# One block of keys for both query halves, scores as 64-row matmuls, and single spread and turn banks

### Which function is being tuned?

```python
def step(s, rkvw):                                   # layer 0, over time
    r_t, k_t, v_t, w_t = rkvw
    a = k_t[..., :, None] * v_t[..., None, :]
    out = jnp.einsum('bhi,bhij->bhj', r_t, u * a + s)
    return (a + w_t[..., :, None] * s, out)
...
q = hidden_state @ Wq + bq                           # layer 1
k = encoder_hidden_state @ Wk + bk
v = encoder_hidden_state @ Wv + bv
q = q.reshape(b, l, KVH, GROUPS, HD).transpose(0, 2, 3, 1, 4)
k = k.reshape(b, s, KVH, HD).transpose(0, 2, 1, 3)
v = v.reshape(b, s, KVH, HD).transpose(0, 2, 1, 3)
scores = jnp.einsum('bkgld,bksd->bkgls', q, k) / sqrt(HD) + mask
out = jnp.einsum('bkgls,bksd->bkgld', softmax(scores), v)
x = layernorm(out @ Wo + bo + hidden_state)
```

### What was edited?

- Keys: before, the key weights were repeated into 256 output channels, in two blocks of 128 (`KEY` of two banks), and expanded into `kd[:, 2, ...]`, four operations on VectorE and four on ScalarE. Now the weights give one block of 128 channels, expanded by four operations on ScalarE. The four on VectorE are gone, and one of the two key products.
- Queries: their channels are put in another order; `qd` has 2 instead of 4 masked copies for each block, so 4 ScalarE operations instead of 8.
- Scores: before, each of the 16 steps had two matmuls over 128 rows and 256 columns. Now each second step has four, each over 64 rows (the lower or the upper 64 partitions) and 256 columns, for two steps together. The lower and the upper half write two banks; the pair of banks alternates by sequence, (1, 2) and (3, 4).
- Banks: the spread of values has one bank instead of two, and so has the turn of the probabilities; each waits for its reader of the step before.
- The tail of `part_two`: one key product, which waits for all but the last two mask additions instead of for all of them.
- The start: the row vectors (`rowt`) are loaded later, under a semaphore of their own, and ScalarE executes a small tanh before anything else. The first column of states is made for 8 steps ahead instead of 4 (`NA`).

```diff
-NA = 4
+NA = 8
...
-        qd = sb("qd", [P, 2, GB, GR, L])
-        kd = sb("kd", [P, 2, GB, 4, L])
+        qd = sb("qd", [P, 2, GB, GH, L])
+        kd = sb("kd", [P, GB, 4, L])
...
-        VR, SCB, PTB, OB, RO = (0, 1), (2, 3), (4, 5), 6, 7
+        VR, SCB, PTB, OB, RO = 0, ((1, 2), (3, 4)), 5, 6, 7
...
-            sp.dma_start(rowt[:, :], rows.rearrange("(a n) -> a n", a=1).to_broadcast([P, NROW])).then_inc(ld_v, 16)
...
+            sp.dma_start(rowt[:, :], rows.rearrange("(a n) -> a n", a=1).to_broadcast([P, NROW])).then_inc(ld_r, 16)
...
-                eng.activation(PTs[:, t % 2, :, :], b(PTB[t % 2], "time"), ACT.Copy).then_inc(a_pt, 1)
+                eng.activation(PTs[:, t % 2, :, :], b(PTB, "time"), ACT.Copy).then_inc(a_pt, 1)
...
                     for i in range(4):
-                        eng.activation(kd[:, 1, :, i, :], b(KEY[1], "time"), ACT.Identity, bias=kbi[:, 1, i:i + 1],
+                        eng.activation(kd[:, :, i, :], b(KEY, "time"), ACT.Identity, bias=kbi[:, i:i + 1],
                                        scale=mk[:, M_K + i:M_K + i + 1]).then_inc(a_kd, 1)
...
-                        for i in range(GR):
+                        for i in range(GH):
                             eng.activation(qd[:, h, :, i, :], b(QB[h], "time"), ACT.Identity, bias=qbi[:, h, i:i + 1],
...
             act.wait_ge(d_const, NCONSTS)
+            eng.activation(warm[:, :], mhalf[:, :], ACT.Tanh)
             norm(0, 0, xn, xt)
...
-                eng.tensor_tensor(sc[:, t % 2, :, :], b(SCB[t % 2], "time"),
+                eng.tensor_tensor(sc[:, t % 2, :, :], b(SCB[t // 2 % 2][t % 2], "time"),
...
-                    dve.wait_ge(p_s, c * NST)
-                    dve.wait_ge(p_K, c * 2 + 1)
-                    for i in range(4):
-                        eng.tensor_scalar(kd[:, 0, :, i, :], b(KEY[0], "time"), mk[:, M_K + i:M_K + i + 1], kbi[:, 0, i:i + 1],
-                                          MUL, ADD).then_inc(d_kd, 1)
...
                 if t == 0:
                     pe.wait_ge(d_g2, g * 2 + 2)
-                elif t == 1:
-                    pe.wait_ge(d_uv, g * 2 + 1)
                 else:
-                    pe.wait_ge(d_a, g * NST + t - 1)
+                    pe.wait_ge(d_a, g * NST + t)
...
-                mm(b(t % 2), one[:, j % 2, :], vst[h][0:NPART * PQ, j // 2, :], start=True, stop=True).then_inc(p_vr, 1)
+                mm(b(VR), one[:, j % 2, :], vst[h][0:NPART * PQ, j // 2, :], start=True, stop=True).then_inc(p_vr, 1)
...
-            def scores(g, t, r):
-                bb, h = divmod(t, 2)
...
-                    pe.wait_ge(a_qd, g * 8 + 4)
-                    pe.wait_ge(d_kd, g * 4 + 4)
+                    pe.wait_ge(a_qd, g * 4 + 4)
                     pe.wait_ge(a_kd, g * 4 + 4)
-                if t == 1:
-                    pe.wait_ge(a_qd, g * 8 + 8)
-                if t >= 2:
-                    pe.wait_ge(d_ms, g * NST + t - 1)
-                for i in range(2):
-                    m = mm(bank[SCB[t % 2]][:, 256 * i:256 * i + 256], qd[:, h, bb, 2 * i:2 * i + 2, :].rearrange("p g l -> p (g l)"),
-                           kd[:, h, bb, :, :].rearrange("p k s -> p (k s)"), start=True, stop=True)
-                m.then_inc(p_s, 1)
+                if bb >= 2:
+                    pe.wait_ge(d_ms, g * NST + 2 * bb - 2)
+                for c in range(2):
+                    for n in range(2):
+                        at = slice(n * L, n * L + L)
+                        m = mm(bank[SCB[bb % 2][n]][:, 256 * c:256 * c + 256], qd[at, c, bb, :, :].rearrange("p g l -> p (g l)"),
+                               kd[at, bb, :, :].rearrange("p k s -> p (k s)"), start=True, stop=True)
+                        if c == 1:
+                            m.then_inc(p_s, 1)
...
             def turn_probs(g, t):
                 pe.wait_ge(a_ex, g * NST + t + 1)
-                if t >= 2:
-                    pe.wait_ge(a_pt, g * NST + t - 1)
+                if t >= 1:
+                    pe.wait_ge(a_pt, g * NST + t)
...
-            def keys(g, h, a):
+            def keys(g, a):
...
-                    pe.wait_ge(d_ms, (a + 1) * NST)
-                channels(b(KEY[h], "time"), lambda kh: W("K", kh, h * P, P), lambda kh: ct[:, kh, :, :], p_K)
+                    pe.wait_ge(d_ms, a * NST + NST - 2)
+                channels(b(KEY, "time"), lambda kh: W("K", kh), lambda kh: ct[:, kh, :, :], p_K)
...
-                        if a is not None:
-                            scores(a, t, r)
+                        if a is not None and t % 2 == 0:
+                            scores(a, t // 2, r)
                     elif r is not None:
                         if t == NST:
-                            turn_input(r + 1)
-                        else:
-                            keys(r, t - NST - 1, a)
+                            turn_input(r + 1, a)
+                        elif t == NST + 1:
+                            keys(r, a)
```

More of the change, by code:

```diff
@@ L25 @@
 WEIGHTS = [("w1", 5 * DM), ("td1", DD), ("Wv", E), ("Wk", E), ("Wr", E), ("Wg", E), ("Wo", E), ("Wfk", E),
-           ("Wfr", E), ("Wfv", E), ("Q", E), ("K", E), ("V", KVH * S), ("O", E)]
+           ("Wfr", E), ("Wfv", E), ("Q", E), ("K", P), ("V", KVH * S), ("O", E)]
 W_AT, W_ALL = {}, 0
@@ L46 @@
 NPART, PQ = 3, 32
-NA = 4
-M_G, M_K, NMASK = 0, 4, 8
-NCONSTS, NSET = 7, 8
+NA = 8
+M_G, M_K, NMASK = 0, 2, 6
+GH = GR // 2
+NCONSTS, NSET = 7, 7
 NROW = 3 * E + KVH * S
@@ L76, in xattn_kernel @@
         rowt = sb("rowt", [P, NROW])
-        qsc = sb("qsc", [P, GR])
-        qbi = sb("qbi", [P, 2, GR])
-        kbi = sb("kbi", [P, 2, 4])
+        qsc = sb("qsc", [P, GH])
+        qbi = sb("qbi", [P, 2, GH])
+        kbi = sb("kbi", [P, 4])
         onef = sb("onef", [NPART * PQ, 2, P])
@@ L85, in xattn_kernel @@
         minus = sb("minus", [P, NT])
+        warm = sb("warm", [P, NT])
         epst = [sb(f"epst{k}", [P, NT]) for k in range(3)]
@@ L171, in xattn_kernel @@
         KEY, XA, H1, TD1, TD2, VB, KB, RB, GTB, UB = (
-            (2, 3), (0, 1), (0, 1), 2, (3, 0), (1, 2), (3, 0), (1, 2), (3, 0), (1, 2))
+            2, (0, 1), (0, 1), 2, (3, 0), (1, 2), (3, 0), (1, 2), (3, 0), (1, 2))
         VAL, OTB, VAR, W1B, RGB, SPR, WOB, XB, FKB, FRB, FVB, HTB, QB = (
             6, (4, 5), 7, (4, 5), 7, (6, 7), (4, 5), (6, 7), (4, 5), (6, 7), (4, 5), (6, 7), (4, 5))
-        VR, SCB, PTB, OB, RO = (0, 1), (2, 3), (4, 5), 6, 7
+        VR, SCB, PTB, OB, RO = 0, ((1, 2), (3, 4)), 5, 6, 7
         XXX = [(1, 0), (2, 0), (0, 0), (3, 0), (1, 1), (0, 1), (2, 1), (3, 1), (4, 0), (4, 1)]
@@ L185, in sem @@
             return es.enter_context(nc.semaphore(n))
-        ld_x, ld_c, ld_s, ld_m, ld_w, ld_w2, ld_wm, ld_cn, ld_id, ld_one, ld_v, st_out = map(
-            sem, "ld_x ld_c ld_s ld_m ld_w ld_w2 ld_wm ld_cn ld_id ld_one ld_v st_out".split())
+        ld_x, ld_c, ld_s, ld_m, ld_w, ld_w2, ld_wm, ld_cn, ld_id, ld_one, ld_v, ld_r, st_out = map(
+            sem, "ld_x ld_c ld_s ld_m ld_w ld_w2 ld_wm ld_cn ld_id ld_one ld_v ld_r st_out".split())
         d_const, d_set, d_one = sem("d_const"), sem("d_set"), sem("d_one")
@@ L207, in xattn_kernel @@
         (p_var, d_vs, d_vi, a_sd, p_rg, a_rg, p_sp, d_t1, d_t2, d_og, p_wo, d_x1, d_mixc, p_fk, a_rk, a_kk, p_fr, a_tr, p_fv, d_y1,
-         d_hid, q_hb, p_hT, a_hT, ld_h, p_q, a_qd, p_K, d_kd, a_kd, p_V, d_V) = map(sem, (
+         d_hid, q_hb, p_hT, a_hT, ld_h, p_q, a_qd, p_K, a_kd, p_V, d_V) = map(sem, (
              "p_var d_vs d_vi a_sd p_rg a_rg p_sp d_t1 d_t2 d_og p_wo d_x1 d_mixc p_fk a_rk a_kk p_fr a_tr p_fv d_y1 "
-             "d_hid q_hb p_hT a_hT ld_h p_q a_qd p_K d_kd a_kd p_V d_V").split())
+             "d_hid q_hb p_hT a_hT ld_h p_q a_qd p_K a_kd p_V d_V").split())
         (p_s, d_ms, d_mx, q_dx, a_ex, p_pt, a_pt, p_av, d_ri2, d_on, p_ot, a_ot, p_w1, d_x3, q_fg, q_fb) = map(sem, (
@@ L269, in _ @@
             load_s(1)
-            sp.wait_ge(p_K, 2)
+            sp.wait_ge(p_K, 1)
             sp.wait_ge(p_V, 1)
@@ L286, in _ @@
                 store(g - 2)
-                sp.wait_ge(p_K, g * 2)
+                sp.wait_ge(p_K, g)
                 sp.wait_ge(p_V, g)
@@ L398, in _ @@
             rstd(0, 0)
-            pool.wait_ge(ld_v, 64)
+            pool.wait_ge(ld_v, 48)
             part_one(0, None, None)
             part_two(0, None)
+            pool.wait_ge(ld_r, 16)
             part_one(1, 0, None)
@@ L529, in part_one @@
                     act.wait_ge(p_s, c * NST)
-                    act.wait_ge(p_K, c * 2 + 2)
+                    act.wait_ge(p_K, c + 1)
                     for i in range(4):
-                        eng.activation(kd[:, 1, :, i, :], b(KEY[1], "time"), ACT.Identity, bias=kbi[:, 1, i:i + 1],
+                        eng.activation(kd[:, :, i, :], b(KEY, "time"), ACT.Identity, bias=kbi[:, i:i + 1],
                                        scale=mk[:, M_K + i:M_K + i + 1]).then_inc(a_kd, 1)
@@ L693, in recur @@
```

(59 more changed lines are left out.)

### What did one profiled run look like?

One profiled execution on the slowest core, in us unless ns is written; L12 is line 12 of the kernel. 1 busy time (PEld: TensorE's weight loads), 2 busy tenths in 40 slices (PEclk: granted clock), 3 DMA queues, 4 the chain that ended last, 5 costly groups with the idle time before them and its releaser, 6 DMA issues. The chain is left out here.

```text
span 614.8 us, 7260 instructions
## 1 busy us (share of the span) xinstructions
PE 530.0 (86%) x2168; PEld 323.2 (53%) x2168; DVE 406.8 (66%) x750; ACT 234.3 (38%) x425; POOL 244.0 (40%) x256
## 2 busy tenths in 40 slices
PE   1898779999899999899899998899899997678973
PEld 0233225436466765455467673455567674257972
DVE  3436995982699947853999836854999726426741
ACT  3032022355434435174434433274334322365531
POOL 1133551233366620546566600545666500254442
PEclk9979788799999999799999978899999978699986
DMA  9401001001000011012000100012000001000000
GB/s 326 149 1 52 0 5 68 2 13 38 1 0 2 1 58 34 1 28 93 1 1 1 56 2 34 1 39 81 0 1 0 18 0 35 0 35 0 2 1 34
DMA packets 9745, 18.63 MB, mean 30 GB/s; under 512 B 1712, under 2 KB 6128, under 8 KB 9712
## 3 DMA queue, kind: packets, MB, share of 16 engines
q1 hardware_dynamic: 8624, 14.85, 7.3%
q10 hardware_dynamic: 1088, 3.41, 1.5%
HBM read 13.01 MB, written 2.10 MB: 25 GB/s over the span
## 5 line engine op out<-in xcount | busy, mean ns | idle before, releaser
L349 POOL TENSOR_TENSOR pr<-Sr,rT 128x512 f32<-128x512 f32 x64 | 81.3, 1271 | 108.6 <-DVE Sr L703 108.6
L703 DVE TENSOR_TENSOR_SCAN Sr<-wS,aS 128x512 f32<-128x512 f32 x64 | 89.4, 1397 | 7.5 <-DVE aS L694 3.1
L456 ACT ACTIVATE xm<-xm 128x512 f32<-128x512 f32 x64 | 40.3, 630 | 129.0 <-POOL xm L355 129.0
L1001 PEld LDWEIGHTS bank<-Vd,xm 128*128 128x128 f32 x512 | 64.8, 195 | 45.8 <-issue 42.3
L960 PE MATMUL bank<-pr,Ct 128*128 128x512 f32 x128 | 73.6, 659 | 7.4 <-POOL pr L349 7.4
L355 POOL TENSOR_TENSOR xm<-xm,nmx 128x512 f32<-128x512 f32 x64 | 66.7, 1042 | 27.0 <-DVE nmx L719 25.5
L1001 PE MATMUL bank<-Vd,xm 128*128 128x18 f32 x512 | 66.1, 263 | 11.5 <-DVE On L728 10.2
L980 PE MATMUL bank<-kd,qd 128*128 128x256 f32 x256 | 67.5, 386 | 4.9 <-ACT qd L591 4.3
L331 POOL TENSOR_TENSOR xm<-tj,xs 128x512 f32<-128x512 f32 x24 | 27.7, 1178 | 109.5 <-DVE tj L682 89.6
L912 PE MATMUL bank<-xm,Wt 128*128 128x512 f32 (+1 forms) x144 | 68.1, 614 | 2.6 <-DVE tj L682 2.6
L980 PEld LDWEIGHTS bank<-kd,qd 128*128 128x128 f32 x256 | 46.6, 189 | 16.2 <-ACT qd L591 8.2
(11 more groups left out here) (125 smaller groups left out, 762.7 us busy)
## 6 DMA issues: line engine op xcount, KB each, us to landing
xt<-x SPq DMA_DIRECT2D x5, 512.0 KB, 3.5
ct<-ctxT SPq DMA_DIRECT2D x4, 512.0 KB, 3.2
hid<-x SPq DMA_DIRECT2D x4, 512.0 KB, 3.3
Wt<-wpack ACTq DMA_DIRECT2D x1, 1856.0 KB, 13.4
out<-x SPq DMA_DIRECT2D x3, 512.0 KB, 2.7
Wt<-wpack ACTq DMA_DIRECT2D x1, 1024.0 KB, 7.6
mt<-mask SPq DMA_DIRECT2D x8, 128.0 KB, 2.6
xn<-sx SPq DMA_DIRECT2D x16, 64.0 KB, 2.3
```

The source lines that it names most:

```text
L349: eng.tensor_tensor(pr[:, t % 2, :, :], Sr[:, t % 3, :, :], rT[:, t // 8, :, :], MUL).then_inc(q_pr, 1)
L703: eng.tensor_tensor_scan(Sr[:, t % 3, :, :].rearrange(fl), wS[:, h, :, :].rearrange(fl), aS[:, t % NA, :, :].rearrange(fl), 0.0, MUL, ADD) ...
L1001: m = mm(bank[OB][:, 18 * i:18 * i + 18], PTs[:, t % 2, 2 * i:2 * i + 2, :].rearrange("p k s -> p (k s)"), Vd[:, bb, 2 * h + i % 2, :, :]. ...
```

### What were the times without the change?

| what | value |
|---|---|
| time, median of 3 runs | 618.07 us (615.64 to 622.78) |
| profiled execution: its own time, its span | 616.57 us, 614.8 us |
| TensorE matmuls busy (PE) | 530.0 us, 86% |
| TensorE weight loads busy (PEld) | 323.2 us, 53% |
| VectorE busy (DVE) | 406.8 us, 66% |
| ScalarE busy (ACT) | 234.3 us, 38% |
| GpSimd busy (POOL) | 244.0 us, 40% |
| mean granted TensorE clock | 0.917 |
| stretch 425 to 497 us (third `part_two` with both halves): PE, DVE busy; clock | 66.17, 57.79 us; 1.00 |
| stretch 497 to 553 us (last `part_one`): PE, DVE busy; clock | 41.32, 23.05 us; 0.79 |
| stretch 553 to 585 us (last `part_two`): PE, DVE busy; clock | 29.31, 22.93 us; 1.00 |

### Faster or slower?

Slower: a run takes 2.2% more time than it did.

The changed kernel takes 631.86 us (630.35 to 632.52) where the kernel before takes 616.86 us in the same comparison: the ratio is 1.0224 (95% interval 1.0148 to 1.0301), so it is slower by about 2.2%. The profiled execution took 632.23 us, its span is 630.4 us (614.8 before), and the mean granted TensorE clock is 0.860 (0.917 before).

A forecast was written before the change was run, and what follows sets the result against it. The prediction took VectorE to set the pace of the interleaved stages, with gains at the edges and in the last attention. Terms summed to about 21 us, taken as 17 us for shared waits: likeliest 601 us, range 590 to 613 us.

The forecast's parts named there:

- the last attention as a sum of durations at one clock: Last attention, 2.20 us a step: overlapping 64-row halves would save 0.25 us a step, 4 us over 16.
- The other side: Halves don't overlap, one turn bank stalls TensorE: 0.3 us in each of 64 steps, 19 us, about 622 us; slower chance 0.08.
- VectorE sets the pace of the interleaved stages: Three stages interleaving recurrence and attention: steps last 3.58 us, VectorE never idle, so cheaper TensorE scores gain nothing in 48 steps.
- The edges: Where gains were expected: key product 7 us, query expansion 5.5 us, VectorE key operations 3 us, table load 1.28 us.
- The key product that went: One of two key products, each 1.81 us on the chain, goes in four stages: 7 us.
- The query expansion: Half of 5.47 us goes in the last stage, 2.7 us, plus 1 us per interleaved stage: about 5.5 us.
- The keys' operations on VectorE: Four VectorE operations of 0.67 us leave each of four first parts, mostly hidden behind TensorE: 3 us in all.
- The table load: The 1.28 us load ahead of the first normalization moves off the path.

### Why was the prediction wrong?

The prediction was 601 us, faster; measured were 631.86 us, slower by 2.2%. About half of the 31 us between them is the low clock of the last attention: with that undone, by a few matmuls in one pause, the kernel took 616.12 us. The other 15 us are gains that did not come, most of them at the edges of the stages, and smaller losses.

**Main cause.** The last attention ran at half the TensorE clock. In the kernel before it ran at 2.4 GHz and took 35.2 us from its first to its last mask addition; in the changed kernel it ran at 1.2 GHz for about 44 us and took 48.5 us, 13.3 of the 15.6 us that the span grew. Two things of the change make it together. First, the scores of the first two sequences are over in 2.00 us, and TensorE then pauses 2.42 us for the first exponential; the clock falls there. Filling the pause once with three matmuls of 512 columns kept the clock at 2.4 GHz and brought the kernel to 616.12 us. Second, the scores are matmuls over 64 rows, and with them the clock comes back only near the end of this attention, although TensorE is busy with hardly a gap. Leaving the pause and giving the later score matmuls of this stage 128 rows (their scores are then sums of both halves) brought the clock back after about 7 us and the kernel to 624.41 us. With 64 rows and no overlap, as all later score matmuls took the lower half (the upper half's scores were left out), the clock stayed low for over 45 us and the kernel took 647.48 us.

Two limits of this. The fall does not need the pause of 2.42 us: with 128-row scores in all stages TensorE waited only 1.13 us there, and 1.24 us for ScalarE's copy out of the one turn bank, and the clock fell too. Whether two turn banks would have kept it was not tried. And 64 rows do not hold the clock everywhere: at the starts of the interleaved stages, with spread and gather matmuls beside the scores, it was back after some 7 us.

The Trainium skill, page "TensorE: Matmul & The Clock Gate", Part 1, says that the default is the throttled clock and that activity of TensorE releases it. That the clock falls at a pause agrees with it; but TensorE was busy for 43.22 of 44 us by the profile and the clock stayed at 1.2 GHz, so the profile's busy share does not tell whether the clock will come back.

**The step that failed: the last attention as a sum of durations at one clock.** The prediction took 0.25 us a step, 4 us in all, from the overlap of the 64-row halves, priced at the clock of the kernel before, and had no term for the clock itself. With the low clock two steps took 7.09 us instead of 4.40. Overlap there is: the halves start 7 ns apart, and eight instructions take 1.13 us at 2.4 GHz, where four over 128 rows took 1.03 us. The Trainium skill, page "TensorE: Matmul & The Clock Gate", Part 3, says that matmuls in different row groups can run at the same time; the trace agrees. The same overlap makes the pause longer: 2.42 us, where 128-row scores in the same order left 1.13 us.

The size was half of what was forecast. With the pause filled, so that the clock was equal, two steps took 4.14 instead of 4.40 us: 0.13 us a step, 2 us over 16. The time from the first score to the end of the span did fall by 4.9 us (56.9 instead of 61.8 us), near the 4 us, but by luck: 2.65 us of it came at the last step alone (1.78 instead of 4.43 us), whose scores now stand ahead of the first output projection and no longer behind it.

**The other side, named wrongly.** The prediction's way to a slower kernel was that the halves would not overlap and that one turn bank would make TensorE wait in every step. The halves overlapped, the interleaved steps kept their 3.58 us, and the kernel before with one turn bank alone took 0.9994 of its time (0.996 to 1.0028).

**VectorE sets the pace of the interleaved stages: right.** A step there takes 3.58 us before and after. But each of the three stages takes 0.5 to 1.1 us more. Each now starts with some 7 us at the low clock (0.57 over the 8 us from 436 us on, where the kernel before stood at 1.00 at the same place), and in one step there VectorE waits 0.56 us for the spread of the values. With 128-row scores in all stages the low clock at those starts was gone and the stages took no longer than before, 53.6, 54.2 and 54.2 us from first to last recurrence product (53.9, 54.2 and 54.2 before).

**The edges: mis-sized.** Four terms, 17 us expected of them:

- The key product that went: 1.81 us each, 7 us for four. From the last recurrence product to the first value projection it now takes 11.54 instead of 12.47 us behind the first interleaved stage, and 11.5 instead of 12.5 us behind the third: 0.9 to 1.0 us less, not 1.81. Without it TensorE waits for VectorE's last averages, as values of two steps share one bank. Behind the first stage, which has no attention, the value projection came 3.2 us sooner (5.39 instead of 8.61 us), but the next recurrence began only 0.2 us sooner.
- The query expansion: 5.5 us expected, nothing came in the changed kernel, and with the pause filled 0.8 us in the last attention (7.67 instead of 8.47 us from the first to the fifth mask addition). The 5.47 us stood on the chain because the chain went through the second step's scores. What the stage really starts with is the first scores, and these had needed four operations; now they need all four that are left, and start 5.23 instead of 4.93 us after the start of the query product.
- The keys' operations on VectorE: 3 us expected. From the value projection behind the third interleaved stage to the first mask addition of the last attention it takes 56.5 instead of 56.9 us. In four runs whose program is the same up to there it took 57.4 to 57.5 us, so nothing shows, of this and the expansion together.
- The table load: 1.28 us expected. The first recurrence product came 1.1 us sooner, and in the traces of the other runs with this start 0.6 to 2.2 us sooner, so the size fits as far as these can tell. The row vectors are loaded later too, and the two were not tried apart.

In place of the rest, the first part behind the first interleaved stage became 3.5 us longer: its clock was 0.57 from 228 to 240 us, where it had been 1.00 in the kernel before. Here are the stretches of the changed kernel and of the kernel before.

```profile
228.00:240.00 12.00, 12.00 (x40) 7.46 (x39) 4.20 (x9) 4.78 (x7) 0.00 (x0) 0.57 0.01 1
```

```profile
228.00:240.00 12.00, 11.66 (x64) 8.49 (x65) 9.01 (x18) 5.14 (x7) 0.00 (x0) 1.00 0.00 1
```

With 128-row scores everywhere this low stretch was there as well (0.52 from 225 to 239 us), so the 64 rows are not what sets it off. In the kernel before the second key product stood just ahead of it (from 225.02 us); whether its loss sets off the low clock there was not tried. Nor was it tried what each edge brings by itself.

### What carries over to other kernels?

Price a cut on TensorE at both clocks: a score phase that is over sooner leaves a pause, and a stage that is bound by TensorE pays for the whole time that the clock stays low behind it (13.3 us here). Before narrow-row matmuls go into such a stage, look for the pauses ahead of it; a few full-row matmuls in one pause were worth 15.7 us here. And an operation on the chain counts only as far as the work that the next engine really needs first.

### What did the runs show of the hardware?

- A granted clock of 0.50 held for 45 us in which TensorE had no idle time: the stage had score matmuls that all took the same 64 rows, beside 128-row turns and values with 18 columns. With 128 rows in the scores alone, behind the same pause and with the same number of columns, it came back after about 7 us.
- The clock also fell where TensorE's waits were 1.54 us ahead of the scores (128 rows, 3.72 us), 1.13 us behind them and 1.24 us behind the first turn.
- The same 64-row matmuls at 2.4 GHz kept that clock for the whole last attention (37 us at 1.00) when the pause ahead was filled.
- The order in which the halves stood in the program did not change their overlap: eight instructions took 2.08 us at 1.2 GHz with the halves alternating or one after the other, started in pairs 7 or 13 ns apart, against 3.77 us when all used the same 64 rows.
